# A vision tower's scan with two states of 64 channels on the partitions, scores in units of two heads, and another order of the work

## The chip, the cores and the metric

One core of a Trainium2 chip runs the kernel. The metric is the device time of one launch in microseconds; the time before is the median of three runs. The profile is of one further execution.

## What is computed

64 images go through a patch embedding, a selective scan (Mamba) block and an attention block with a gated low-rank part, each block followed by a layer norm of the sum with its input:

```python
def step(h, inp):
    dt, bt, ct, xt = inp
    a_bar = jnp.exp(dt[:, :, None] * a_mat)
    h = a_bar * h + dt[:, :, None] * bt[:, None, :] * xt[:, :, None]
    y = jnp.einsum('bn,bdn->bd', ct, h) + d_param * xt
...
h = tokens(x)                                   # 197 tokens of 192
h = _layernorm(h + mamba(h))                    # 384 channels, 16 states
h = _layernorm(h + attention(h))                # 12 heads of 16
```

In the attention block the queries, keys and values are a linear map plus the output of the two best of eight experts of rank 16, weighted by a softmax over their logits. All arithmetic is float32.

## The kernel before

**Tiling.** The images are taken in 32 pairs; a pair has T = 2 x 197 = 394 tokens, which lie along the free dimension, with channels on the partitions. The five engines run programs written by hand, joined by semaphores; the helper class `Order` counts what each has done. Five stages work at the same time on five successive pairs (`STAGE`): `e` (patches to tokens `hT`), `f` (front: the input projections `xz0` to `xz5`, convolution in `cv`, SiLU, step size `dt` by softplus, B and C), `s` (the scan), `a` (output projection, norm, gate, attention) and `z` (last projection, norm, output). So a letter in front of a name (`a s0`, `f bc`) is the stage. The middle of the program is a loop over two pairs (`program`).

**The scan.** 384 channels times 16 states are 48 groups of 128. With SR = 4, the 128 partitions hold 32 channels times 4 states; with NM = 4 sets of states and 12 channel groups the 48 groups are done in 24 steps of two. In each step k:

- GpSimd forms u = dtx * B (`term`, L542), two steps ahead;
- ScalarE forms the two decays exp(dt * A) in PSUM (`decay`, L620), one step ahead;
- VectorE does the two scans (`scan`, L841) and, a step later, multiplies both by C (`times_c`, L834);
- TensorE adds the states (`sums`, L1021): a 128x32 matrix of ones and zeros, `sumR`, sums the four states of each channel into 32 rows of the y bank. The two halves of two steps go to four groups of 32 columns, so there is one sum every SB = 2 steps. Every eight steps 128 channels are complete; the sum then starts with the `diagD` matmul (L1016), and VectorE multiplies by the gate z (`yz0`, `yz1`, `yz2`, L878). `yz2` of a pair is done in the first step of the next.

The u tiles are six buffers; GpSimd waits for the sum of the step six back. dt and dtx go through DRAM to be repeated over the states (`load_dt`, `load_dtx`), and so do B and C (`load_b`, `load_c`); the DMAs are issued by SyncE in a fixed order.

**What surrounds it.** Everything else is put between the steps by four tables, `PE_PLAN`, `ACT_PLAN`, `DVE_PLAN` and `POOL_PLAN`: step number to a list of works. On VectorE a step is scan(n, 0), times_c(n-1), scan(n, 1); works at n stand ahead of it, those at n.3 before the second scan, those at n.6 behind it. On ScalarE works at n stand behind decay(n+1, 0) and those at n.5 behind decay(n+1, 1). On TensorE works at n stand behind the sum of step n-2. Each engine goes through its list in order, so a work that has to wait holds up all behind it.

**Attention.** `out0`, `out1` are the output projection with the residual (L1079 to L1081), then `stats` and the aggregation on VectorE (L906, L911), ln and exp on ScalarE (`dev`, L710, L712), a small shift on VectorE (L914), the norm on ScalarE (`norm`, L718), transposes (`h1T`, L1089), gate logits and the experts' way down (`gate`, L1097 to L1102), the choice of two experts on VectorE (`gate1`, `gate2`, L924 to L953), their weights spread over the ranks by TensorE (`spread`, L1108), the product `aw` (L958), and q, k, v from h1 and aw (L1124 to L1127, L1115 to L1117). `raw` (L1057) is the projection of the step size to one number a token, written to all 128 rows of a bank at once; ScalarE's `abs` and `relu` read it (L668, L673).

The scores are computed twice. `s0` to `s5` (L1135) have queries on the partitions and give the row maxima (`max0` to `max5`, L963); a unit k is one image and four heads, four PSUM banks with a head each, and a head has 32 rows (`HSLOT`) of the array. `m` (L1143, L971) takes the maxima into q; `t0` to `t5` (L1153) are the scores transposed, `e` their exponentials (L755), `pv` the product with the values (L1163), `o` its copy (L763), `r` (L1171, L768, L770) the row sums' inverse. PSUM has two banks for decays, one for y, four (AB) for attention and one (FB) for the front, the patches and `pv`. A work waits in `free` until the last users of its banks are read. A unit of s or t takes all four AB banks:

```python
banks.update({w: set(range(AB, AB + NAB)) for w in wide})
```

Of the kernel before, what the change touches and what calls it, by code (L numbers as in the profile page):

```python
# [18 lines left out]
HSLOT = 32  # L19
# [12 lines left out]
SR = 4  # L32
# [46 lines left out]
class Order:  # L79
# [30 lines left out]
}  # L110
ACT_PLAN = {
# [6 lines left out]
}  # L118
DVE_PLAN = {
# [5 lines left out]
}  # L125
POOL_PLAN = {
    0: ["z on"], 10: ["f series"], 11: ["f small"], 13: ["f dt", "f dtx"],
# [14 lines left out]
def tower_kernel(nc, x, w_patch, pos, cls, b_patch, w_in, w_conv, w_proj_bc, w_proj_dt, w_dt, b_dt,  # L142
# [8 lines left out]
    with ctx:  # L151
# [3 lines left out]
        def sem(name):  # L155
# [8 lines left out]
        wbc_sb = sb("wbc_sb", [128, DC, 2 * NST])  # L164
        wraw_sb = sb("wraw_sb", [128, DC, 1])
# [31 lines left out]
        bcs = sb("bcs", [2 * NST, T])  # L197
# [7 lines left out]
        shift = [sb(f"shift{k}", [ROWS, NTILE]) for k in range(2)]  # L205
# [6 lines left out]
        gs = sb("gs", [ROWS, NTILE])  # L212
        aw = sb("aw", [128, T])
# [16 lines left out]
        scr = nc.dram_tensor("scr", (NPAIR, 2 * NST, T), fp32, kind="Internal").ap()  # L230
# [15 lines left out]
        s_scr = sem("s_scr")  # L246
        s_dts = sem("s_dts")
# [9 lines left out]
        SMALL = 2.0 ** -6  # L257
        embed_pe = sem("embed_pe")
# [30 lines left out]
        units = [(g, j) for j in range(HC) for g in range(G)]  # L289
        attn_pe = sem("attn_pe")  # L290
# [290 lines left out]
        def _(act):  # L581
# [52 lines left out]
            def front(f, what):  # L634
                fbank = PS[:, FB, 0:T]
                b = f.parity
                if what[:2] == "xz":
# [642 lines left out]
```

## Time and profile before

| | |
|---|---|
| median of three runs | 3774.64 us (3769.75 to 3809.54) |
| the profiled execution | 3787.76 us, span 3786.0 us |
| TensorE matmul busy | 2983.6 us, 79% |
| VectorE busy | 3123.6 us, 83% |
| ScalarE busy | 2119.4 us, 56% |
| GpSimd busy | 1741.4 us, 46% |
| mean granted TensorE clock | 0.895 |

Busy is time in which the engine has at least one instruction under way. The granted clock is a share of full speed: 1.0 is 2.4 GHz and 0.5 is 1.2 GHz. A float32 matmul is two records in the trace. Matmuls on separate rows or columns of the array overlap, so their mean duration times their count is far more than their busy time; what a group of them costs is read from its start to the start of the next. Instructions of VectorE overlap by some 0.09 us with the next.

### The profile page before, as it was taken

How to read it: one execution, taken by the hardware profiler on the slowest of the kernel's cores; microseconds unless marked ns; L12 is line 12 of the kernel's file. 1: busy time of each engine (PE TensorE's matmuls, PEld its weight loads, DVE VectorE, ACT ScalarE, POOL GpSimd, SP SyncE). 2: the span in 40 equal slices, each digit the busy share in tenths (PEclk: the TensorE clock that was granted, in tenths of full speed). 3: DMA queues.
4: the chain of work that ended last, by engine and by line, in shares of the span. 5: the costliest groups of instructions: out<-in, count | busy, mean ns of one | idle time of the engine just before them, and what ended most of it. 6: DMA issues, size and time to landing. Idle time of an engine off the chain costs nothing.

```text
span 3786.0 us, 65885 instructions
## 1 busy us (share of the span) xinstructions
PE 2983.6 (79%) x20096; PEld 1698.4 (45%) x20096; DVE 3123.6 (83%) x4380; ACT 2119.4 (56%) x3665; POOL 1741.4 (46%) x932
## 2 busy tenths in 40 slices
PE   5578887878787878878878787878878878888776
PEld 2234444444444444444444444444444444444444
DVE  3888889888888888888788888888888889788871
ACT  2455655565565565665555665565655565565542
POOL 1544445445444444544444444554544545444530
PEclk7789989989889998988989999998989989899886
DMA  4523334433334432334423334432324432333300
GB/s 135 125 72 86 76 89 107 108 85 79 83 77 108 107 81 76 86 81 107 108 77 80 82 86 107 107 91 74 93 70 103 108 98 75 86 78 93 90 4 7
DMA packets 202638, 330.06 MB, mean 87 GB/s; under 512 B 35484, under 2 KB 180956, under 8 KB 198108
## 3 DMA queue, kind: packets, MB, share of 16 engines
q1 hardware_dynamic: 198448, 322.66, 33.5%
q8 instruction: 185, 3.03, 0.3%
q10 hardware_dynamic: 3756, 2.33, 0.2%
q14 instruction: 249, 2.04, 0.2%
HBM read 261.92 MB, written 62.94 MB: 86 GB/s over the span
## 4 chain that ended last, share of the span: by engine, by line
PE 46%; DVE 25%; issue 16%; ACT 10%; ACTq 1%; DVEq 1%; SPq 1%; POOL 0%; DMA 0%; POOLq 0%
DVE u L841 11%; DVE u L834 5%; PE PS L1030 4%; PE PS L1135 4%; PE PS L1021 3%; PE PS L1057 3%; PE PS L1079 3%; DVE mpad L963 3%; ACT region L755 2%; PE PS L1124 2%; DVE cv L862 2%; PE PS L1171 2%; PE PS L1125 2%; PE PS L1127 2%; PE PS L1048 2%
## 5 line engine op out<-in xcount | busy, mean ns | idle before, releaser
L542 POOL TENSOR_TENSOR u<-dtxr,Bb 128x788 f32<-128x788 f32 x768 | 1354.0, 1763 | 1726.4 <-DVE u L834 1376.4
L841 DVE TENSOR_TENSOR_SCAN u<-PS,u 128x394 f32<-128x394 f32 x1536 | 1456.9, 964 | 63.2 <-issue 30.8
L620 ACT ACTIVATE PS<-dtr,negA 128x392 f32<-128x392 f32 x1536 | 899.1, 591 | 994.4 <-DVE u L841 955.2
L834 DVE TENSOR_TENSOR u<-u,Cb 128x788 f32<-128x788 f32 x768 | 787.4, 1025 | 0.3 <-DMA Cb<-scr 0.3
L963 DVE TENSOR_REDUCE mpad<-PS 99x8 f32<-99x1576 f32 x192 | 345.4, 1799 | 127.2 <-PE PS L1135 127.2
L1021 PE MATMUL PS<-u,sumR 128*32 128x394 f32 x3072 | 357.8, 539 | 6.3 <-DVE u L834 6.3
L1135 PE MATMUL PS<-kh,q 32*99 32x197 f32 x3072 | 194.0, 370 | 191.4 <-DVE mpad L963 134.2
L1153 PE MATMUL PS<-q,kh 32*99 32x197 f32 x3072 | 196.4, 374 | 147.1 <-ACT region L755 87.7
L755 ACT ACTIVATE region<-PS 99x1576 f32<-99x1576 f32 x192 | 282.6, 1472 | 43.9 <-PE PS L1153 43.1
L1135 PEld LDWEIGHTS PS<-kh,q 32*99 32x99 f32 x3072 | 124.5, 172 | 297.3 <-DVE mpad L963 114.8
L862 DVE SCALAR_TENSOR_TENSOR cv<-xpad,conv_sb,cv 128x394 f32<-128x394 f32 x288 | 179.2, 631 | 86.5 <-ACT cv L631 76.8
L1153 PEld LDWEIGHTS PS<-q,kh 32*99 32x99 f32 x3072 | 128.3, 178 | 258.8 <-ACT region L755 144.8
L1057 PE MATMUL PS<-xs,wraw_sb 128*128 128x394 f32 x192 | 130.1, 847 | 114.9 <-ACT xs L659 114.9
L1048 PE MATMUL PS<-hT,win_sb 128*128 128x394 f32 x320 | 160.6, 588 | 75.1 <-ACT sz L652 33.1
L1163 PE MATMUL PS<-region,va 99*32 99x197 f32 x3072 | 172.8, 343 | 33.5 <-DVE hT L851 17.7
L1030 PE MATMUL PS<-region,wpatch_sb 128*128 128x392 f32 x384 | 167.6, 597 | 25.5 <-ACT bcs L693 13.0
L1124 PE MATMUL PS<-hcat,wqk_sb 128*128 128x394 f32 x384 | 174.9, 538 | 5.6 <-DVE mpad L963 5.6
L1079 PE MATMUL PS<-wout_sb,sz 128*99 128x192 f32 x768 | 150.0, 332 | 24.3 <-DVE sz L878 20.6
L1125 PE MATMUL PS<-hcat,wqk_sb 65*128 65x394 f32 x384 | 161.8, 502 | 0.0
L1127 PE MATMUL PS<-aw,wqk_sb 128*128 128x394 f32 x384 | 160.5, 499 | 0.0
L1021 PEld LDWEIGHTS PS<-u,sumR 128*32 128x32 f32 x3072 | 69.2, 112 | 192.2 <-issue 162.0
L547 POOL TENSOR_TENSOR o<-o,hcat 128x1182 f32<-128x1182 f32 x32 | 86.1, 2690 | 142.0 <-ACT hcat L770 142.0
(132 smaller groups left out, 4681.4 us busy)
## 6 DMA issues: line engine op xcount, KB each, us to landing
dtr<-dts SPq DMA_DIRECT2D x384, 197.0 KB, 4.5
dtxr<-dxs SPq DMA_DIRECT2D x384, 197.0 KB, 5.2
region<-in_x_dram SPq DMA_DIRECT2D x32, 1176.0 KB, 5.2
Bb<-scr SPq DMA_DIRECT2D x512, 49.2 KB, 3.4
Cb<-scr SPq DMA_DIRECT2D x512, 49.2 KB, 3.8
dts<-dt SPq DMA_DIRECT2D x32, 591.0 KB, 3.0
dxs<-dtx SPq DMA_DIRECT2D x32, 591.0 KB, 4.0
hdump<-hT SPq DMA_DIRECT2D x32, 394.0 KB, 2.7
```

The costliest lines, as they stand in the source:

```text
L542: TT(u[k % NU][:], dtxr[:, g:g + 2, :], Bb[:, m:m + 1, :].to_broadcast([128, 2, T]), ALU.mult).then_inc(input_term, u_done.step(k))
L620: A(images(PS[:, EB + i, 0:T])[:, :, 1:], images(dtr[:, SR * c + h + i, :])[:, :, 1:], ACT.Exp, scale=negA[:, c, h + i, m:m + 1]).then_inc ...
L755: A(pT[k % 2].rearrange("p h k t -> p h (k t)"), PS[0:ROWS, AB:AB + NAB, 0:T], ACT.Exp, scale=SCALE).then_inc(attn_act, a_act.step(what))
L834: TT(u[k % NU][:], u[k % NU][:], Cb[:, m:m + 1, :].to_broadcast([128, 2, T]), ALU.mult).then_inc(c_applied, hc_done.step(k))
L841: V.tensor_tensor_scan(u[k % NU][:, i, :], PS[:, EB + i, 0:T], u[k % NU][:, i, :], 0.0, ALU.mult, ALU.add).then_inc(scanned, h_done.step(( ...
L862: STT(acc, xpad[:, c, :, j:j + LTOK], conv_sb[:, c, j:j + 1], acc, ALU.mult, ALU.add).then_inc(done, order.step(f"conv{c}{j}"))
L963: V.reduce_max(mpad[:, 2 * g:2 * g + 2, 128 * j:128 * j + 128].rearrange("p t (h d) -> p h t d", d=HSLOT)[:, :, :, HD], PS[0:ROWS, AB:AB + ...
L1021: last = MM(PS[SD * (h + i):SD * (h + i + 1), YB, 0:T], sumR[:], u[kk % NU][:, i, :], start=False, stop=(k % SPC == SPC - 1))
L1030: last = MM(PS[:, FB, 0:TP], wpatch_sb[:, k, 0:128], xin[:, k, :], start=(k == 0), stop=(k == KP - 1))
L1079: MM(dst, y[b][:, j, cols(t)], wout_sb[:, j, :], start=(j == 0), stop=False)
L1135: last = MM(PS[0:ROWS, AB + i, qt * LTOK:(qt + 1) * LTOK], q[rows, j, cols(2 * g + qt)], kh[rows, j, g * LTOK:(g + 1) * LTOK], start=True, ...
L1153: last = MM(PS[0:ROWS, AB + i, kt * LTOK:(kt + 1) * LTOK], kh[rows, j, cols(2 * g + kt)], q[rows, j, g * LTOK:(g + 1) * LTOK], start=True, ...
```

## The change

- SR = 2: the partitions hold 64 channels times 2 states, NM = 8, six channel groups, again 24 steps of two groups (two channel groups at one set of states). SB becomes 1: each step has a sum of its own, two matmuls of 64 columns. `dtr` and `dtxr` halve, `Bb` and `Cb` double; a load takes two DMAs instead of four.
- Scores in units of one image and two heads (`halves`), twelve s, max, t and e, with two of the four banks each, even units one pair, odd units the other. `pv` and `o` stay at six.
- `raw` is no longer a matmul of its own: it is a 33rd column of the B and C weights, goes with `bcs` to DRAM and comes back to all partitions in `rawb`, which `abs` and `relu` read.
- The norm is a `tensor_scalar` on VectorE (subtract the mean, times the inverse deviation) that replaces ScalarE's operation and its shift; the last norm's shift goes to GpSimd, in two operations.
- The choice of experts works on the logits less their maximum instead of the probabilities, with two operations fewer; the softmax's sum and inverse come behind it.
- All four tables are new.

```diff
-SR = 4
+SR = 2
...
 PE_PLAN = {
-    5: ["a h1T", "a gate", "f xz5"], 6: ["f raw"], 8: ["a spread", "a q0"], 9: ["a k1", "a k0", "a q1"],
...
+    0: ["f xz1"], 1: ["f xz2", "a out0", "a out1", "f xz3"], 2: ["f xz4", "a h1T", "f xz5", "a gate"],
+    3: ["z proj0", "z proj1"], 4: ["f bc"], 5: ["a spread", "a k1", "a q1", "a k0", "a q0"], 6: ["a s0"],
...
 ACT_PLAN = {
-    23.5: ["e xz0", "a e5", "a o4", "a o5", "a r"],
...
+    0: ["f xz1"], 1: ["f xz2"], 2: ["f xz3"], 2.5: ["a dev", "f xz4"], 3: ["a h1T"], 3.5: ["f xz5"],
+    4: ["a gate", "f silu"], 4.5: ["f bc"], 5: ["z dev"], 5.5: ["z fin"], 6: ["a q1"], 7: ["a k0", "a k1"],
...
+    11.5: ["f lp"], 12: ["f large", "a k2"], 13: ["a q2", "a v1"], 13.5: ["e xz0"], 14.5: ["a e0"],
...
 DVE_PLAN = {
-    0.6: ["a yz2"], 2.3: ["a stats0"], 2.6: ["a stats1", "f conv1"], 3: ["f conv2"], 4.6: ["a shift"],
...
+    1.3: ["a yz2"], 1.6: ["f conv1"], 3.3: ["a stats0", "a stats1"], 4: ["a norm", "f conv2"],
+    4.6: ["a gate1"], 5.3: ["a gate2", "z res", "z stats"], 6: ["a aw"], 9: ["a max0"], 9.6: ["a max3"],
...
 POOL_PLAN = {
-    0: ["z on"], 10: ["f series"], 11: ["f small"], 13: ["f dt", "f dtx"],
+    3: ["z on"], 4: ["z shift"], 10: ["f series"], 11: ["f small"], 12: ["f dt"], 14: ["f dtx"],
...
+        halves = [(g, j, hp) for g, j in units for hp in range(2)]
...
-        banks.update({w: set(range(AB, AB + NAB)) for w in wide})
+        banks.update({w: {AB + 2 * (int(w[1:]) % 2), AB + 2 * (int(w[1:]) % 2) + 1} for w in wide})
...
+                    src = f.of(scr)[2 * NST:2 * NST + 1, :]
...
+                    sp.dma_start(rawb[:], src.partition_broadcast(128)).then_inc(s_raw, 16)
...
-                    g, j = units[int(what[1:])]
+                    g, j, hp = halves[int(what[1:])]
                     free(a, what)
                     pe.wait_ge(attn_act, a_act.last(a, [f"q{j}", f"k{j}"]))
                     for qt in range(2):
-                        for i in range(HPC):
+                        for i in (2 * hp, 2 * hp + 1):
...
+                if what == "norm":
                     dve.wait_ge(attn_act, a_act.count(a, "ln1"))
...
+                    for t in range(NTILE):
+                        TS(h1[a.parity][:, t, 0:EMB], PS[0:ROWS, bank(f"out{t // 2}"), (t % 2) * EMB:(t % 2 + 1) * EMB],
+                           mv[0][:, t, 0:1], rs[0][:, t:t + 1], ALU.subtract, ALU.mult).then_inc(attn_dve, a_dve.step(f"norm{t}"))
...
-                    V.reduce_sum(gs[:], ee, AX.X).then_inc(attn_dve, a_dve.step("gs"))
...
+                            STT(cand, src, 0.0, rev_sb[:], ALU.is_ge, ALU.mult).then_inc(attn_dve, a_dve.step("gc0"))
```

**TensorE, the scores.** The rows below are the scores (`PS<-kh,q`) and the state sums (`sumR`) with what stands between them, before the change; `x8` are eight matmuls, `u0` to `u5` the buffers of the steps.

```order
L1135 MATMUL PS<-kh,q 99x197 x8
L1057 MATMUL PS<-xs0,wbc_sb 32x394 x3
L1135 MATMUL PS<-kh,q 99x197 x8
L1021 MATMUL PS<-u4,sumR 32x394 x2
L1021 MATMUL PS<-u5,sumR 32x394 x2
L1135 MATMUL PS<-kh,q 99x197 x8
L1030 MATMUL PS<-region,wpatch_sb 128x392 x6
```

And the same engine from the first score on, changed:

```order
L1046 MATMUL PS<-u4,sumR 64x394 x2
L1159 MATMUL PS<-kh,q 99x197 x4
L1046 MATMUL PS<-u5,sumR 64x394 x2
L1159 MATMUL PS<-kh,q 99x197 x4
L1046 MATMUL PS<-u0,sumR 64x394 x2
L1138 MATMUL PS<-wv_sb,hcat 99x192
```

Units of eight became units of four, a sum of two buffers at a time became one for each, and the first scores moved ahead of the values.

**TensorE, from the way down to the spread.** Before, with `wraw_sb` the raw projection's weights and `id_sb,region` the spread:

```order
L1101 MATMUL PS<-hcat,wdown_sb 128x394
L1102 MATMUL PS<-hcat,wdown_sb 128x394
L1048 MATMUL PS<-hT,win_sb 128x394
L1049 MATMUL PS<-hT,win_sb 128x394
L1057 MATMUL PS<-xs0,wraw_sb 128x394 x3
L1021 MATMUL PS<-u4,sumR 32x394 x2
L1021 MATMUL PS<-u5,sumR 32x394 x2
L1108 MATMUL PS<-id_sb,region 128x99 x4
```

Changed, with `wo_sb,o` the last projection of the pair before:

```order
L1124 MATMUL PS<-hcat,wdown_sb 128x394
L1125 MATMUL PS<-hcat,wdown_sb 128x394
L1046 MATMUL PS<-u1,sumR 64x394 x2
L1090 MATMUL PS<-wo_sb,o 99x192 x12
L1046 MATMUL PS<-u2,sumR 64x394 x2
L1080 MATMUL PS<-xs0,wbc_sb 33x394 x3
L1046 MATMUL PS<-u3,sumR 64x394 x2
L1131 MATMUL PS<-id_sb,region 128x99 x4
```

The raw projection is gone from ahead of the spread; the last projection and B and C stand there instead, and `xz5` went ahead of the gate.

**VectorE, the end of a pair and the start of the next.** Scans read `u<-PS,u`; `cv` is the first convolution, `sz<-PS,sz` the product with z (`yz2`). Before:

```order
L862 SCALAR_TENSOR_TENSOR cv<-xpad,conv_sb,cv 128x394 x3
L841 SCALAR_TENSOR_TENSOR u<-PS,u 128x394
L834 TENSOR_TENSOR u<-u,Cb 128x788
L841 SCALAR_TENSOR_TENSOR u<-PS,u 128x394
L878 TENSOR_TENSOR sz<-PS,sz 128x394
L841 SCALAR_TENSOR_TENSOR u<-PS,u 128x394
```

Changed:

```order
L884 SCALAR_TENSOR_TENSOR cv<-xpad,conv_sb,cv 128x394 x3
L863 SCALAR_TENSOR_TENSOR u<-PS,u 128x394
L856 TENSOR_TENSOR u<-u,Cb 128x788
L863 SCALAR_TENSOR_TENSOR u<-PS,u 128x394 x2
L856 TENSOR_TENSOR u<-u,Cb 128x788
L900 TENSOR_TENSOR sz<-PS,sz 128x394
```

One more scan and one more multiplication stand ahead of `yz2`.

## Rows read from the trace of the kernel before

**Rows 1.** The page: engines' busy time, and the chain that ended last by engine

```profile
PE 2983.6 (79%) x20096; PEld 1698.4 (45%) x20096; DVE 3123.6 (83%) x4380; ACT 2119.4 (56%) x3665; POOL 1741.4 (46%) x932
...
PE 46%; DVE 25%; issue 16%; ACT 10%; ACTq 1%; DVEq 1%; SPq 1%; POOL 0%; DMA 0%; POOLq 0%
```

**Rows 2.** Windows: us, busy time by engine, granted clock, DMA share, GB/s

```profile
1990.00:2102.13 112.13, 91.06 (x648) 52.79 (x649) 97.14 (x138) 66.61 (x117) 54.77 (x29) 0.94 0.36 90
400.00:1521.00 1121.00, 905.85 (x6188) 518.88 (x6180) 963.04 (x1349) 650.65 (x1126) 538.34 (x287) 0.91 0.35 88
...
2030.00:2032.00 2.00, 2.00 (x4) 1.04 (x4) 1.46 (x2) 1.28 (x1) 0.00 (x0) 0.50 0.00 0
```

**Rows 3.** Timeline of VectorE: start, us, line, tiles, [idle before <-releaser]

```profile
179.76 0.57 DVE L878 TENSOR_TENSOR sz<-PS,sz 128x394 f32<-128x394 f32 x1 [0.78 <-PE PS L1021]
...
2004.55 3.80 DVE L862 SCALAR_TENSOR_TENSOR cv<-xpad,conv_sb,cv 128x394 f32<-128x394 f32 x6
...
2089.02 1.84 DVE L841 TENSOR_TENSOR_SCAN u<-PS,u 128x394 f32<-128x394 f32 x2
...
2091.66 1.83 DVE L841 TENSOR_TENSOR_SCAN u<-PS,u 128x394 f32<-128x394 f32 x2
...
3673.19 0.57 DVE L878 TENSOR_TENSOR sz<-PS,sz 128x394 f32<-128x394 f32 x1 [3.89 <-PE PS L1021]
```

**Rows 4.** Who waited for whom, whole span: us in total, times, longest

```profile
DVE mpad L963 <- PE PS L1135: 127.2, 161, 10.7
...
DVE sz L878 <- PE PS L1021: 105.1, 34, 7.1
DVE aw L958 <- PE PS L1108: 104.5, 32, 5.3
...
DVE cv L862 <- ACT cv L631: 76.8, 32, 6.0
...
DVE st L906 <- PE PS L1081: 26.1, 30, 3.6
```

**Rows 5.** Groups of instructions: count, busy us, mean ns, idle before, releasers

```profile
L620 ACT ACTIVATE PS<-dtr,negA 128x392 f32<-128x392 f32 x1536 | 899.1, 591 | 994.4 <-DVE u L841 955.2 <-issue 23.7 <-DMA dtr<-dts 14.1
...
L963 DVE TENSOR_REDUCE mpad<-PS 99x8 f32<-99x1576 f32 x192 | 345.4, 1799 | 127.2 <-PE PS L1135 127.2
...
L1153 PE MATMUL PS<-q,kh 32*99 32x197 f32 x3072 | 196.4, 374 | 147.1 <-ACT region L755 87.7 <-DVE q L971 58.3
L1135 PE MATMUL PS<-kh,q 32*99 32x197 f32 x3072 | 194.0, 370 | 191.4 <-DVE mpad L963 134.2 <-ACT q L742 33.1 <-ACT va L738 24.1
...
L906 DVE BATCH_NORM_STATS2 st<-PS 99x6 f32<-99x192 f32 x128 | 39.8, 352 | 26.5 <-PE PS L1081 26.1
...
L897 DVE SCALAR_TENSOR_TENSOR shift<-mv,rs 99x4 f32<-99x4 f32 x32 | 30.1, 940 | 0.6 <-ACT rs L700 0.6
```

**Rows 6.** Timeline of TensorE in that pair, columns as in rows 3

```profile
2006.14 4.14 PE L1067 MATMUL PS<-wo_sb,o 128*99 128x192 f32 x24
...
2028.97 3.83 PE L1057 MATMUL PS<-xs,wraw_sb 128*128 128x394 f32 x6 [3.57 <-ACT xs L659]
...
2034.50 0.85 PE L1124 MATMUL PS<-hcat,wqk_sb 128*128 128x394 f32 x2
...
2036.61 0.87 PE L1021 MATMUL PS<-u,sumR 128*32 128x394 f32 x8
...
2064.66 4.22 PE L1030 MATMUL PS<-region,wpatch_sb 128*128 128x392 f32 x12
...
2070.76 0.87 PE L1021 MATMUL PS<-u,sumR 128*32 128x394 f32 x8
2071.57 0.93 PE L1135 MATMUL PS<-kh,q 32*99 32x197 f32 x16
2072.42 2.20 PE L1035 MATMUL PS<-region,wpatch_sb 128*64 128x392 f32 x12
2074.55 1.24 PE L1143 MATMUL PS<-id_sb,mpad 99*128 99x99 f32 x12
```

More of the change, by code:

```diff
@@ L458, in part @@
                     if a:
-                        left = a_pe.count(a, "out1")
+                        left = a_pe.last(a, ["out0", "out1"])
                         sp.wait_ge(attn_pe, left)
@@ L463, in part @@
                     sp.dma_start(hR[:], src).then_inc(s_hr, 16)
+                if f:
+                    dst = f.of(scr)
+                    ready = f_act.count(f, "bc")
+                    sp.wait_ge(front_act, ready)
+                    sp.dma_start(dst, bcs[:]).then_inc(s_scr, 16)
+                    src = f.of(scr)[2 * NST:2 * NST + 1, :]
+                    written = f.times(16, 16)
+                    taken = f_act.last(f.plus(-1), [f"abs{DC - 1}", f"relu{DC - 1}"]) if f.has(-1) else None
+                    if f.has(-1):
+                        sp.wait_ge(front_act, taken)
+                        apart(sp)
+                    sp.wait_ge(s_scr, written)
+                    sp.dma_start(rawb[:], src.partition_broadcast(128)).then_inc(s_raw, 16)
                 if z:
@@ L650, in front @@
                         if f.has(-2):
-                            act.wait_ge(attn_pe, a_pe.count(f.plus(-2), "out1"))
+                            act.wait_ge(attn_pe, a_pe.last(f.plus(-2), ["out0", "out1"]))
                         A(sz[b][:, m - DC, :], fbank, ACT.Copy).then_inc(front_act, f_act.step(what))
@@ L663, in front @@
                 if what == "abs":
-                    act.wait_ge(front_pe, f_pe.count(f, "raw"))
+                    act.wait_ge(s_raw, f.times(16, 16))
                     if f.has(-1):
@@ L712, in attn @@
                     A(rs[0][:], rs[0][:], ACT.Exp, scale=-0.5).then_inc(attn_act, a_act.step("ln1"))
-                if what == "norm":
-                    if a.has(-2):
-                        act.wait_ge(end_dve, z_dve.count(a.plus(-2), "res1"))
-                    act.wait_ge(attn_dve, a_dve.count(a, "shift"))
-                    for t in range(NTILE):
-                        A(h1[a.parity][:, t, 0:EMB], PS[0:ROWS, bank(f"out{t // 2}"), (t % 2) * EMB:(t % 2 + 1) * EMB],
-                          ACT.Identity, scale=rs[0][:, t:t + 1],
-                          bias=shift[0][:, t:t + 1]).then_inc(attn_act, a_act.step(f"norm{t}"))
                 if what == "h1T":
@@ L760, in attn @@
                     act.wait_ge(attn_pe, a_pe.count(a, f"pv{k}"))
-                    if k == 0 and a.has(-1):
+                    if a.has(-1):
                         act.wait_ge(end_pe, z_pe.count(a.plus(-1), "proj1"))
@@ L907, in attn @@
                     if k == 1:
-                        dve.wait_ge(attn_dve, a_dve.count(a, f"st{NTILE - 1}"))
+                        dve.wait_ge(attn_dve, a_dve.last(a, [f"st{t}" for t in range(NTILE)]))
                         apart(dve)
@@ L1140, in attn @@
                         free(a, f"m{j}")
-                        pe.wait_ge(attn_dve, a_dve.last(a, [f"max{k}" for k, (_, jj) in enumerate(units) if jj == j]))
+                        pe.wait_ge(attn_dve, a_dve.last(a, [f"max{k}" for k, (_, jj, _) in enumerate(halves) if jj == j]))
                         for t in range(NTILE):
@@ L1146, in attn @@
                 if what[0] == "t":
-                    g, j = units[int(what[1:])]
+                    g, j, hp = halves[int(what[1:])]
                     free(a, what)
@@ L1150, in attn @@
                     for kt in range(2):
-                        for i in range(HPC):
+                        for i in (2 * hp, 2 * hp + 1):
                             rows = slice(HSLOT * i, HSLOT * (i + 1))
@@ L1159, in attn @@
                     free(a, what)
-                    pe.wait_ge(attn_act, a_act.last(a, [f"e{k}"] + [f"v{t}" for t in range(NTILE)]))
+                    pe.wait_ge(attn_act, a_act.last(a, [f"e{2 * k}", f"e{2 * k + 1}"] + [f"v{t}" for t in range(NTILE)]))
                     for kt in range(2):
```

133 lines of the change are left out of this document (72 added, 61 removed), and 26 rows, old and new, of tables (ACT_PLAN, DVE_PLAN, PE_PLAN).

## The prediction

> **What bounds the kernel now.** I read the page first. VectorE is busy 83% of the span and TensorE 79%; no other engine comes near. Yet the chain that ended last runs 46% through TensorE, 25% through VectorE and 16% through issue [rows 1]. So neither engine is a bound alone: both are in-order queues, and the time is VectorE's work plus the places where it stands still for TensorE. The reader is to see there that the share of busy time names the wrong engine by itself.
>
> Next the windows: one pair of images is 112.13 us long, with VectorE busy for 97.1 and TensorE for 91.1; over ten pairs VectorE has 963 of 1121 us (96.3 per 112.1) at a mean granted clock of 0.91 [rows 2]. From the timeline the last product with z of the first pair is at 179.76 and that of the last pair at 3673.19, so the 31 periods between them average (3673.19 - 179.76)/31 = 112.7 us [rows 3]. The other 292 us are filling and draining. I predict the period and leave the ends alone.
>
> Then the waits of VectorE by group [rows 4]: 127.2 us before the score maxima, 105.1 before the product with z, 104.5 before `aw`, 76.8 before the first convolution, 26.1 before the statistics. Together 439.6 us, over 32 pairs 13.7 us a pair. They are all waits on TensorE, the first convolution's through ScalarE's copy of `xz0`.
>
> **The waits that go.** Score maxima: today a score unit fills all four banks, so TensorE can't write the next before the maximum is read, and the two engines take turns. With two heads and two banks a unit, the next is written while this one is reduced. Product with z (`yz2`): it asks for the last sum of the states behind the swaps and an `xz` matmul; moved from step 0.6 to 1.3 it has a scan and a multiplication more in front. `aw`: TensorE runs the raw projection in front of the spread, and waited 3.57 us for SiLU there; that projection is gone, and two products, the statistics and a scan stand between the weights and `aw`. Convolution: ScalarE took `xz0` at step 23.5, now at 13.5. I cost these five waits at nothing left, -13.7 us, and put what is late next into the terms below.
>
> **VectorE's own work.** The two tiny shifts go: 940 ns each in their row [rows 5], less the 0.09 us by which neighbours overlap, -1.8 (half to GpSimd, which has the time). The gate loses two operations out of 17, each on 99x32 and shorter than the statistics' 0.35, -0.4. The norm comes over from ScalarE: four operations on 99x192 from PSUM, for which the statistics row, same shape and source, says 352 ns, some 0.30 net [rows 5]: +1.2. Bounds: 0.2 and 0.57 each, the first the data alone, the second the duration of a product with z [rows 3]. Maxima: twelve instead of six. The row of 1576 elements has 1799 ns, that of 192 has 352; between them 788 elements take 0.97, or 0.88 net, against 1.71 net: 12 x 0.88 - 6 x 1.71 = +0.3. Sum: -0.7, so VectorE's floor stays near 96 us a pair.
>
> **TensorE's work.** This is where the change costs. Today a sum covers two steps: four matmuls on four groups of 32 columns. From its start to the next instruction it is 0.81 us (2070.76 to 2071.57 in [rows 6]). After, each step has its own sum: two matmuls of 64 columns. The nearest row is the second patch matmul, 128x64 in twos: three rounds in 2.13 us, 0.71 a round (2072.42 to 2074.55 in [rows 6]). A single round also pays for entering and leaving, as today's does. I take 0.8 a sum: 24 x 0.8 - 12 x 0.8 = +9.6 (low end 0.71: +7.4).
> Scores: today eight matmuls of 32 rows, four side by side, 0.85 (2071.57 to 2072.42 in [rows 6]). A half has four matmuls, two side by side and still two rounds deep. No row shows one. Low end: half the time, 0.43, if neighbouring halves fill each other's rows. High end: 0.85, as the depth sets it. The sum's rows lean to the depth (four side by side cost what two cost in the patch rows), so I take 0.85 and give back some where two halves stand next to each other: twelve s and twelve t, +10.2 at most, about +9 taken.
> The raw projection was 3.83 us [rows 6] at a granted 0.50 [rows 2], the lower level, and would be 2.0 at the full one: -2.0. In all +16 to +18. At a mean of 0.91 some (1 - 0.91)/0.5 x 112 = 20 of TensorE's 91.1 us are at the lower level, so the full-clock work goes from about 80 to 97, against VectorE's 96.
>
> On the scores the Trainium skill has a rule ("TensorE: Matmul & The Clock Gate", section "Measured speedup vs the span model"): tiles side by side take about the time of one matmul plus 4 ns a tile, so a pack that holds half as many saves nothing. By that rule a half costs the 0.85 of a whole; and the sum would be the one taken below; if cost went with the work, a half would be 0.43 and the time near rival B's. The rule speaks against the change, and the trace's 0.81 against 0.71 agrees in kind for column groups, but no row shows it for two row groups.
>
> **What comes back.** TensorE has no slack between the transposes of h1 and the first t. In the changed order it does there, by [rows 6]: bc 2.0 (the raw one at the full level), projections 4.0 (twelve matmuls of 192, 0.33 each), six k and q at 2.1, from 2034.50 to 2036.61, 12.6; xz5, down and xz0, each two thirds of such a k, 4.2; one diagonal, a third, 0.7; first patches with one v pair, 2064.66 to 2070.76, 6.1, the other v pair 2.0; second patches 2.1; the transposes of m 1.2 for twelve records, by which h1's eight are 0.8, the spread's eight 0.8 and the gate's sixteen 1.6; twelve s 10.2; ten sums 8.0. Together 56.3 us. VectorE's work in the same stretch is its 95.6 less what stands outside: thirteen steps of 2.64 (two scans and a multiplication, 2089.02 to 2091.66), 34.3; two convolutions 3.8; two products with z 1.0; statistics 1.7; the norm 1.2 [rows 3, 5]. That leaves 53.6. Handing over between engines, some ten times 0.2, adds 2 to TensorE's path, and gate and down run at the lower level after a spell of waiting, as the raw projection did: +1.4. So VectorE waits 56.3 + 2 + 1.4 - 53.6 = 6.1 us in it, mostly at the gate, the residual, `aw` and the first maximum.
> In the first steps ScalarE's `xz3` at step 2 stands ahead of `decay(3,1)`. TensorE gives xz3 only behind out0 and out1 (twenty matmuls of 192, 6.6) and its own 1.4, 8.7 us after yz2 with the rest of xz2; with ScalarE's two copies and the decay (0.59 each, [rows 5]) scan(3,1) can start at 10.4, and VectorE arrives at 8.9 (two steps, a convolution, the statistics): 1.5 more.
> Total that comes back: 7.6 us. From t to the next yz2 TensorE has twelve t, six value products, thirteen sums, a diagonal, the swaps and xz1, some 29.5 us, VectorE 31, so VectorE leads there, with 1 us to spare.
> The DMA side I cost at nothing: B and C double in bytes, dt and dtx halve, no wait on a load is among VectorE's [rows 4], and the loads go out at the same steps as before. The new read of the raw row goes out some 5 us ahead of ScalarE's step 8. If that cover is gone it costs the queue behind it, two scans, under 2 us a pair.
>
> **The sum.** -13.7 - 0.7 + 7.6 = -6.8 us a pair, a period of 106. Over 31 periods -211. The profiled execution took 3787.8, 1.8 over its span of 3786.0 and 0.35% over the median shown, 3774.6. 3787.8 - 211 = 3577; times 3774.6/3787.8, 3564, say 3565.
>
> **The rivals.**
> A, the forecast: 106 a pair, 3565. Own range 3490 to 3680: the stall term between 5 and 11. Chance 0.50.
> B, halves side by side and a fast clock: neighbouring halves overlap, TensorE's stretch falls by 5 and no longer leads. Back come 2 or 3 us, the period is 101, 3787.8 - 31 x 11.7 = 3425, at the median's level 3413. For it: whole groups run side by side in the rows today; against it: only six times do two halves stand side by side. Chance 0.16.
> C, little change: TensorE runs the stretch at the low level for 10 us more, as its mean of 0.91 over ten pairs against the 0.94 of the pair I read lets one expect for some. That is +5 on the stretch: period 110 to 112, 3690 to 3765. Chance 0.18, about half of it within 1%.
> D, slower: TensorE becomes the bound. Its 91.1 us busy keep their slow spells, and on them come 9.6 + 10.2 - 3.8 = +16, so 107; what it can't fill is the chain yz2, out, statistics, norm, transposes, gate, in which it idles for 7 to 9 us whatever the order. Period 115, +2.3 x 31 = +71, 3846 at the median's level; with 118, 3940. It decides from the point where busy plus that idle passes 112.7. For it: a sum and a half score that cost their whole. Against it: of the 21 us a pair that it idles, (191.4 + 147.1)/32 = 10.6 stand before the two kinds of scores [rows 5], where the halves give it a second pair of banks. Chance 0.16.
>
> **How the numbers follow.** The time is A's. The range 3430 to 3830 takes in A and C, most of B and the nearer half of D. About 1% is what a measurement of this kernel tells from no change, 3737 to 3812. Faster: A, B and half of C, less 0.01 for A's far end, 0.74; within 1%: half of C and what D and A have there, 0.11; slower: the rest of D, 0.15.
>
> **What would show it.** Right: maxima's waits below 40 us in all; waits before yz2 and the convolution near nothing; VectorE busy per pair 95 to 97; sums of 64 columns 0.75 to 0.85 to the next instruction; the half scores near 0.85; TensorE over 90% busy; the new waits at gate, residual, aw and first maximum of 1 to 2 us each. Wrong: a half score at 0.45 (then B), TensorE without gaps and VectorE waiting before every maximum (then D), or scans waiting for decays all along the pair, which would mean that ScalarE's new order and not TensorE leads.

## The result, and the profile after

The changed kernel takes 3456.1 us (median of four runs, 3447.4 to 3464.5) against 3778.9 for the kernel before on the same chip: a ratio of 0.9115, with a 95% interval of 0.9059 to 0.9172 (the ratio is worked out over all the runs; the quotient of the two medians, 0.915, lies within that interval). The profiled execution took 3464.5 us, its span is 3462.7. The page of the changed kernel, engines and chain, beside [rows 1]:

```profile
PE 3189.0 (92%) x19904; PEld 1796.9 (52%) x19904; DVE 3093.7 (89%) x4571; ACT 2084.1 (60%) x3717; POOL 1733.0 (50%) x996
...
PEclk8799999999999999999999999999999999999887
...
PE 68%; DVE 15%; issue 8%; ACT 6%; POOL 1%; ACTq 1%; DMA 1%; DVEq 0%; SPq 0%; POOLq 0%
```

TensorE has passed VectorE in share, and now carries two thirds of the chain. The windows give the price of a pair. The first answer is of the kernel before, from its first to its last product with z (the ends of that stretch are in [rows 3]); the second is the same stretch of the changed kernel, with the two rows that bound it; then ten pairs, and the stretch from the transposes of h1 to the first t of the pair traced in the middle:

```profile
179.76:3673.19 3493.43, 2812.48 (x19352) 1610.33 (x19352) 2995.77 (x4186) 2022.28 (x3496) 1668.94 (x892) 0.91 0.34 87
```

```profile
174.40:3360.30 3185.90, 3024.03 (x19168) 1708.54 (x19168) 2962.75 (x4372) 1988.61 (x3557) 1659.13 (x952) 0.97 0.32 90
...
400.00:1521.00 1121.00, 1066.18 (x6773) 601.53 (x6773) 1044.56 (x1528) 705.16 (x1264) 593.28 (x340) 0.98 0.33 94
1932.70:1988.84 56.14, 55.80 (x310) 32.80 (x308) 52.74 (x85) 35.09 (x62) 28.34 (x17) 1.00 0.12 43
```

```profile
174.40 0.56 DVE L900 TENSOR_TENSOR sz<-PS,sz 128x394 f32<-128x394 f32 x1
...
1930.99 0.98 DVE L863 TENSOR_TENSOR_SCAN u<-PS,u 128x394 f32<-128x394 f32 x1 [1.25 <-ACT PS L646]
...
1947.90 0.56 DVE L983 TENSOR_TENSOR aw<-hcat,PS 128x394 f32<-128x394 f32 x1 [1.26 <-PE PS L1131]
...
1957.46 0.98 DVE L988 TENSOR_REDUCE mpad<-PS 99x4 f32<-99x788 f32 x1 [0.49 <-PE PS L1159]
...
3360.30 0.57 DVE L900 TENSOR_TENSOR sz<-PS,sz 128x394 f32<-128x394 f32 x1 [0.98 <-PE PS L1046]
```

Divide both stretches by their 31 periods: the period went from 112.7 to 102.8 us. VectorE's work in it went from 96.6 to 95.6 (2995.77/31, 2962.75/31), its idle time from 16.1 to 7.2, TensorE's busy time from 90.7 to 97.5, the granted clock from 0.91 to 0.97. Of the 323 us that the span lost, 31 x 9.92 = 307 are in the periods and 16 in the two ends. In the stretch that I had summed, TensorE is busy for 55.80 of 56.14 us at the full clock.

The waits of VectorE in the changed kernel, beside [rows 4]:

```profile
DVE u L863 <- ACT PS L646: 61.2, 66, 4.6
DVE mpad L988 <- PE PS L1159: 60.0, 127, 8.6
DVE u L863 <- issue: 47.1, 25, 4.5
DVE region L906 <- PE PS L1090: 40.0, 6, 31.7
DVE aw L983 <- PE PS L1131: 31.7, 30, 1.3
...
DVE st L925 <- PE PS L1104: 13.3, 10, 3.6
...
DVE cv L884 <- ACT cv L657: 5.9, 2, 3.0
...
DVE sz L900 <- PE PS L1046: 1.0, 1, 1.0
```

The five groups that made 439.6 us before are 60.0 + 1.0 + 31.7 + 5.9 + 13.3 = 111.9 now. TensorE's timeline in that pair, columns as in [rows 6]:

```profile
1955.69 0.88 PE L1046 MATMUL PS<-u,sumR 128*64 128x394 f32 x4
1956.50 0.91 PE L1159 MATMUL PS<-kh,q 32*99 32x197 f32 x8
1957.34 0.88 PE L1046 MATMUL PS<-u,sumR 128*64 128x394 f32 x4
...
1968.54 0.94 PE L1159 MATMUL PS<-kh,q 32*99 32x197 f32 x16
1969.41 0.93 PE L1041 MATMUL PS<-xs,diagD 128*128 128x394 f32 x2
...
1998.91 1.12 PE L1177 MATMUL PS<-q,kh 32*99 32x197 f32 x16
1999.96 0.88 PE L1187 MATMUL PS<-region,va 99*32 99x197 f32 x16
```

From start to start a sum takes 0.81, a half score alone 0.84, and two neighbouring halves, whose sixteen records stand in one row, 0.87 together (1968.54 to 1969.41), or 1.05 where the second came a little late (1998.91 to 1999.96).

### The profile page after: what moved, and what is told of

Its sections match the earlier page's. It is cut to its first block, busy times and chain, and to the rows that moved or that the text cites. A ratio compares the mean times of both kernels' runs of the same rounds, so it can differ in the third digit from the quotient of the medians.

```text
span 3462.7 us, 65483 instructions
## 1 busy us (share of the span) xinstructions
PE 3189.0 (92%) x19904; PEld 1796.9 (52%) x19904; DVE 3093.7 (89%) x4571; ACT 2084.1 (60%) x3717; POOL 1733.0 (50%) x996
## 4 chain that ended last, share of the span: by engine, by line
PE 68%; DVE 15%; issue 8%; ACT 6%; POOL 1%; ACTq 1%; DMA 1%; DVEq 0%; SPq 0%; POOLq 0%
PE PS L1046 11%; PE PS L1159 8%; DVE u L863 7%; PE PS L1148 4%; PE PS L1177 4%; PE PS L1090 4%; PE PS L1102 4%; PE PS L1151 4%; ACT PS L646 4%; PE PS L1149 4%; PE PS L1055 3%; DVE u L856 3%; PE PS L1073 2%; DVE cv L884 2%; PE PS L1074 2%
## 5 line engine op out<-in xcount | busy, mean ns | idle before, releaser
L560 POOL TENSOR_TENSOR u<-dtxr,Bb 128x788 f32<-128x788 f32 x768 | 1321.5, 1721 | 1205.8 <-DVE u L856 1044.3
L863 DVE TENSOR_TENSOR_SCAN u<-PS,u 128x394 f32<-128x394 f32 x1536 | 1449.6, 962 | 119.2 <-ACT PS L646 61.2
L1046 PE MATMUL PS<-u,sumR 128*64 128x394 f32 x3072 | 716.3, 534 | 137.7 <-DVE u L856 107.0
L856 DVE TENSOR_TENSOR u<-u,Cb 128x788 f32<-128x788 f32 x768 | 759.0, 988 | 1.1 <-DMA Cb<-scr 1.0
L988 DVE TENSOR_REDUCE mpad<-PS 99x4 f32<-99x788 f32 x384 | 364.1, 969 | 61.3 <-PE PS L1159 60.0
L1046 PEld LDWEIGHTS PS<-u,sumR 128*64 128x64 f32 x3072 | 164.6, 138 | 431.6 <-issue 256.6
L775 ACT ACTIVATE region<-PS 99x788 f32<-99x788 f32 x384 | 315.7, 824 | 48.2 <-PE PS L1177 47.9
L1159 PE MATMUL PS<-kh,q 32*99 32x197 f32 x3072 | 302.1, 348 | 12.0 <-DVE mpad L988 6.3
L1159 PEld LDWEIGHTS PS<-kh,q 32*99 32x99 f32 x3072 | 201.8, 161 | 170.7 <-issue 121.1
L1177 PE MATMUL PS<-q,kh 32*99 32x197 f32 x3072 | 278.4, 355 | 7.0 <-ACT region L775 1.1
L1177 PEld LDWEIGHTS PS<-q,kh 32*99 32x99 f32 x3072 | 182.2, 166 | 157.2 <-ACT region L775 82.3
L884 DVE SCALAR_TENSOR_TENSOR cv<-xpad,conv_sb,cv 128x394 f32<-128x394 f32 x288 | 217.8, 756 | 14.2 <-ACT cv L657 5.9
L678 ACT ACTIVATE sz<-PS 128x394 f32<-128x394 f32 x96 | 47.9, 499 | 191.4 <-PE PS L1074 191.4
```

The costliest lines, as they stand in the source:

```text
L560: TT(u[k % NU][:], dtxr[:, g:g + 2, :], Bb[:, m:m + 1, :].to_broadcast([128, 2, T]), ALU.mult).then_inc(input_term, u_done.step(k))
L775: A(pT[k % 2][:, 2 * hp:2 * hp + 2].rearrange("p h k t -> p h (k t)"), PS[0:ROWS, AB + 2 * hp:AB + 2 * hp + 2, 0:T], ACT.Exp, scale=SCALE) ...
L856: TT(u[k % NU][:], u[k % NU][:], Cb[:, m:m + 1, :].to_broadcast([128, 2, T]), ALU.mult).then_inc(c_applied, hc_done.step(k))
L863: V.tensor_tensor_scan(u[k % NU][:, i, :], PS[:, EB + i, 0:T], u[k % NU][:, i, :], 0.0, ALU.mult, ALU.add).then_inc(scanned, h_done.step(( ...
L988: V.reduce_max(mpad[:, 2 * g:2 * g + 2, 128 * j:128 * j + 128].rearrange("p t (h d) -> p h t d", d=HSLOT)[:, 2 * hp:2 * hp + 2, :, HD], PS ...
L1046: last = MM(PS[SD * (h + i):SD * (h + i + 1), YB, 0:T], sumR[:], u[kk % NU][:, i, :], start=False, stop=(k % SPC == SPC - 1))
```

## The experiments

Each ratio is against the kernel before, run on the same chip; the changed kernel's is 0.9115. Differences in microseconds between two experiments are differences of medians, many of them taken on different chips; where they are small, the intervals of the ratios decide.

**1. Four states of 32 channels again, the rest of the change left in.**

```diff
-SR = 2
+SR = 4
```

> The changed kernel with SR = 4 again, all tables as changed: a sum every two steps instead of every step. Each sum costs 0.81 us either way, so TensorE does 12 x 0.81 = 9.7 us a pair less. Theory 1 (TensorE's stretch from the transposes to t still leads in the changed kernel): VectorE's waits for TensorE, 1.9 us a pair before the maxima, 1.0 before aw and 0.3 before q, mostly go, 2 to 3 us a pair, 3360 to 3400 us. Theory 2 (VectorE leads, TensorE's 99% of a pair is cover): within 0.5% of the changed kernel, 3440 to 3475 us. Theory 3 (two states buy something of their own: u buffers free a step earlier, fewer and larger loads): slower, above 3490 us.

Measured: 3793.8 us, 0.9975 (0.9941 to 1.0010). The third theory: the whole gain is gone, though TensorE has only half as many sums to make. The rows of this kernel name something that my prediction had left out, GpSimd's product with B (L560), VectorE's with C (L856) and a gate operation (L953):

```profile
L560 POOL TENSOR_TENSOR u<-dtxr,Bb 128x788 f32<-128x788 f32 x768 | 1384.0, 1804 | 1643.1 <-PE PS L1046 1002.9 <-DVE u L856 621.8 <-DMA Bb<-scr 15.9
L856 DVE TENSOR_TENSOR u<-u,Cb 128x788 f32<-128x788 f32 x768 | 964.9, 1256 | 0.5 <-DMA Cb<-scr 0.5
...
L953 DVE SCALAR_TENSOR_TENSOR gk<-gk,rev_sb 99x32 f32<-99x32 f32 x32 | 51.9, 1620 | 0.0
```

The same of the changed kernel:

```profile
L560 POOL TENSOR_TENSOR u<-dtxr,Bb 128x788 f32<-128x788 f32 x768 | 1321.5, 1721 | 1205.8 <-DVE u L856 1044.3 <-PE PS L1046 146.4 <-DMA Bb<-scr 10.3
L856 DVE TENSOR_TENSOR u<-u,Cb 128x788 f32<-128x788 f32 x768 | 759.0, 988 | 1.1 <-DMA Cb<-scr 1.0
...
L953 DVE SCALAR_TENSOR_TENSOR gk<-gk,rev_sb 99x32 f32<-99x32 f32 x32 | 5.9, 183 | 0.0
```

With four states one sum covers two steps, so the buffer `u` of the even step comes free only behind the odd one. GpSimd then waits 1002.9 us for sums instead of 146.4. Of the 331 us by which the span grew, VectorE's busy time has 256, and two of its operations 964.9 + 51.9 - 759.0 - 5.9 = 252 of them: its products become longer, more than its waits do. Not all of them: the median product takes 956 ns and the longest 2561, in the changed kernel 953 and 1700. Two experiments test that from both sides.

**2. Four states, with each step's sum issued and signalled by itself.** The counts in the waits follow.

```diff
-            n_done = Order(range(NSTEP // SB))
+            n_done = Order(range(NSTEP))
-                first = k - SB + 1
+                first = k
-                    if p and k % SB == SB - 1:
+                    if p:
```

> The changed kernel with four states of 32 channels again, but each step's sum issued and signalled by itself instead of two steps together, so that a buffer of u comes free as early as with two states. TensorE issues as many columns for the sums as with two states. Theory R (the release: with four states GpSimd's product of an even step waits for the sum of the next step too, 1002.9 us of such waits, comes late and then runs beside VectorE's products, which take 1.26 us instead of 0.99): nearly all of it comes back, 3450 to 3520, GpSimd's waits for the sums under 250 us and the product with C near 0.99 us. Theory L (something else in the layout of four states, its tables or its transfers of four bands, makes the steps dearer): 3650 to 3800, the product stays above 1.15 us.

Measured: 3436.2 us, 0.9055 (0.9030 to 0.9079). All of it comes back. Its rows:

```profile
L560 POOL TENSOR_TENSOR u<-dtxr,Bb 128x788 f32<-128x788 f32 x768 | 1321.5, 1721 | 1180.5 <-DVE u L856 1012.9 <-PE PS L1046 147.4 <-DMA Bb<-scr 12.2
...
L856 DVE TENSOR_TENSOR u<-u,Cb 128x788 f32<-128x788 f32 x768 | 755.6, 984 | 0.2 <-DMA Cb<-scr 0.2
```

**3. Two states as in the change, but the buffer released in couples.**

```diff
-                    pool.wait_ge(state_summed, n_done.count(p, (k - NU) // SB))
+                    pool.wait_ge(state_summed, n_done.count(p, (k - NU) // 2 * 2 + 1))
```

> The changed kernel with two states, but GpSimd's product of a step waits for the sum of the second step of its couple, as it did with four states; nothing else is changed. Theory R: most of the 338 us between two and four states goes, 3650 to 3800, GpSimd waits some 1000 us for the sums and VectorE's product with C takes over 1.15 us. Theory L: within 30 us of the changed kernel, 3440 to 3490.

Measured: 3702.9 us, 0.9751 (0.9718 to 0.9783), with 873.3 us of waits for sums and a product with C of 1216 ns. The diff shows one of two places; the wait on the pair before is changed alike. One wait, moved by a step in every second step, costs 247 us, and VectorE's busy time has 220 of them (3313.4 - 3093.7). The theory of the release holds both ways. The granted clock is lower in both slow kernels (0.886 in experiment 1, 0.935 here, for 0.961 of the changed kernel); what that costs by itself was not separated. The timelines of this kernel, VectorE first and GpSimd behind, show how:

```profile
2012.82 2.55 DVE L856 TENSOR_TENSOR u<-u,Cb 128x788 f32<-128x788 f32 x1
2015.29 0.97 DVE L988 TENSOR_REDUCE mpad<-PS 99x4 f32<-99x788 f32 x1
...
2024.10 0.98 DVE L863 TENSOR_TENSOR_SCAN u<-PS,u 128x394 f32<-128x394 f32 x1 [0.72 <-POOL u L560]
2024.99 2.57 DVE L856 TENSOR_TENSOR u<-u,Cb 128x788 f32<-128x788 f32 x1
```

```profile
2010.17 1.72 POOL L560 TENSOR_TENSOR u<-dtxr,Bb 128x788 f32<-128x788 f32 x1 [8.55 <-PE PS L1046]
2011.84 2.69 POOL L588 TENSOR_TENSOR dt<-dt,cv 128x1182 f32<-128x1182 f32 x1
2014.49 2.45 POOL L560 TENSOR_TENSOR u<-dtxr,Bb 128x788 f32<-128x788 f32 x1
...
2024.03 2.71 POOL L591 TENSOR_TENSOR dtx<-dt,xs 128x1182 f32<-128x1182 f32 x1
```

GpSimd waited 8.55 us for a sum, so its `dt` ran until 2014.53, beside VectorE's product of 2012.82. That product took 2.55 us: the 1.71 until GpSimd's operation ended, and then about the 0.86 that it takes alone (0.95, less the 0.09 by which neighbours overlap). The product at 2024.99 did the same beside `dtx`: 1.75 until 2026.74, and 0.82 more. GpSimd's next operation took 2.45 instead of 1.72, as it had to wait in turn. The scan at 2024.10, which reads PSUM and one SBUF operand, ran beside `dtx` in its usual 0.98. The page "SBUF — State Buffer" of the Trainium skill, section "SBUF: two separate sides", calls this an exclusive lock: a VectorE operation with two SBUF inputs and a GpSimd operation that reads SBUF take turns by whole instructions. The trace agrees, for these two products within 0.04 us.

**4. The kernel before with two states alone.**

```diff
-SR = 4
+SR = 2
```

> The kernel before with SR = 2 alone: whole units, the old order. Theory 1 (the gain of two states comes in any order, from the earlier release of u): GpSimd waited 331 us for the sums before and VectorE's product with C took 1.03 us, so 24 of those products times 0.04 and a part of the waits, -30 to -100 us: 3680 to 3770. Theory 2 (two states only fit the new order: here TensorE's dearer sums, +9.6 us in a pair, push the units later): 3800 to 3950.

Measured: 4036.5 us, 1.0649 (1.0608 to 1.0690): the second theory, and beyond its range. Its waits, beside [rows 4]:

```profile
DVE mpad L963 <- PE PS L1135: 326.8, 159, 10.6
DVE sz L878 <- PE PS L1021: 171.9, 57, 7.8
DVE aw L958 <- PE PS L1108: 86.9, 32, 6.0
```

GpSimd waits 42.1 us for sums instead of 331.4, and VectorE's busy time falls from 3123.6 to 3087.5. But the sums' own busy time goes from 357.8 to 754.1, and in the old order they push the scores and the last product with z back: +199.6 and +66.8 us of waits. The dearer sums are the cost that my rival D named, here in the old order. But TensorE isn't the full engine that D expected: it is busy for 83% of the span, VectorE for 77%.

**5. The kernel before with half score units and pairs of banks alone**, in the places of its whole units; each unit's name in the plans becomes two.

```diff
+        halves = [(g, j, hp) for g, j in units for hp in range(2)]
-        banks.update({w: set(range(AB, AB + NAB)) for w in wide})
+        banks.update({w: {AB + 2 * (int(w[1:]) % 2), AB + 2 * (int(w[1:]) % 2) + 1} for w in wide})
```

> The kernel before with the scores alone cut in halves, each with two of the four banks; in the tables each unit is replaced in its place by its two halves, all else (four states, raw projection, norm on ScalarE, order) as before. The two halves of a unit are neighbours on TensorE, so they cost it no more. Theory 1 (halves are the gain): the 127 us of waits before the maxima and part of TensorE's 191 and 147 us before the scores go, 3 to 5 us a pair, 3620 to 3690 us. Theory 2 (the order is the gain, halves alone leave the alternation because both halves of a unit are asked for together): within 1% of before, 3740 to 3810 us.

Measured: 3839.8 us, 1.0110 (1.0038 to 1.0182). The waits before the maxima fell from 127.2 to 78.0 us, those before the product with z rose from 105.1 to 139.1, and TensorE's busy time from 2983.6 to 3186.3. The second theory holds, a little above its range: halves without the new order gain nothing. But my expectation had a step wrong. It said that the two halves of a unit, being neighbours, cost TensorE no more than the unit; its busy time grew by (3186.3 - 2983.6)/32 = 6.3 us a pair. Of the six couples of first scores in one traced pair one takes 0.87 us, the others 1.04 to 2.45.

**6. The changed kernel with halves that still claim all four banks.**

```diff
-        banks.update({w: {AB + 2 * (int(w[1:]) % 2), AB + 2 * (int(w[1:]) % 2) + 1} for w in wide})
+        banks.update({w: set(range(AB, AB + NAB)) for w in wide})
```

> The changed kernel, but each half unit of scores claims all four banks in the table of banks (it still writes two). Theory 1 (the gain is that TensorE writes one half while the other is reduced): TensorE and VectorE take turns twelve times, the waits before the maxima grow from 60 us to over 200 us, neighbours no longer run side by side, and the time is 3700 us or more. Theory 2 (the gain is the order: yz2, xz0, aw and the raw projection moved): 3480 to 3560 us.

Measured: 4573.9 us, 1.2007 (1.1915 to 1.2099), with this in its waits:

```profile
DVE mpad L988 <- PE PS L1159: 677.3, 276, 8.6
DVE u L863 <- ACT PS L646: 427.1, 272, 5.1
```

TensorE and VectorE take turns twelve times where they took turns six times. So the new order stands on the second pair of banks.

**7. Neighbouring halves put apart.** First everywhere, then for the second scores alone:

```diff
-    8: ["a v0", "a s1", "a s2"], 9: ["e patch0", "a s5", "a s4"],
+    8: ["a s1", "a v0", "a s2"], 9: ["a s5", "e patch0", "a s4"],
...
-    15: ["a pv0", "a t3", "a t4"],
+    15: ["a t3", "a pv0", "a t4"],
```

> The changed kernel with another TensorE instruction put between the two halves wherever two stand side by side (s1 s2, s5 s4, s10 s11, t3 t4, t7 t6, t11 t10). Nothing else moves by more than one place. Theory 1 (two neighbouring halves run in the time of one, 0.87 against 1.68, and TensorE leads): TensorE has 4 us a pair more, of which the three pairs of s lie in the leading stretch, 2 to 2.4 us; 3500 to 3540 us. Theory 2 (TensorE does not lead, or neighbours do not overlap): within 0.5%, 3440 to 3475 us.

> The changed kernel with the second half scores t3, t4 and t7, t6 and t11, t10 no longer neighbours (a value product or a step between them); the first scores stay as they are. Theory N (neighbouring halves run at once on the array, 0.87 us for two instead of 1.69): three couples lose up to 0.8 us each, 32 pairs times 2.4 is 77 us at most, and in a row in which TensorE is busy for 94% of the time most of it shows: 3500 to 3540. Theory S (in this row ScalarE's exponentials, not TensorE, set the pace there): within 20 us of the changed kernel, 3440 to 3480.

The first gave 3824.4 us, 1.0053 (1.0026 to 1.0080), but it is no clean test: `s1` ahead of `v0` makes TensorE wait for a maximum with `v0` behind it. TensorE's weight loads for the first scores wait 115.5 us for maxima instead of 24.0; VectorE's waits before the maxima are 274.6 us, those for ScalarE's decays 185.2. What it shows is how narrow the order is: a few swaps cost the whole gain. The second gave 3483.5 us, 0.9177 (0.9143 to 0.9211), between the ranges of both theories. In the traced pair the second scores have one couple instead of three (`t6` and `t9`, neighbours now) and take 1.7 us more; TensorE's busy time rose by (3235.8 - 3189.0)/32 = 1.5 a pair. So the overlap is real. That it is on the path is not shown: the median is 27.4 us higher, 0.9 a pair, but the interval overlaps that of the changed kernel (0.9059 to 0.9172).

**8. A loop body of four pairs instead of two.**

```diff
-            with engine.Fori(2, (NPAIR - 2) // 2) as j:
-                it(j, 0)
-                it(j, 1)
+            with engine.Fori(1, NPAIR // 4 - 1) as j:
+                for s in range(4):
+                    it(j, s)
```

> The changed kernel with a loop body of four pairs instead of two: 6 passes instead of 13, so 7 boundaries fewer. Theory B (the pause at a boundary, 3.9 us in the chain of waits, and TensorE's 1.2 GHz for some 10 us behind it are paid in full): 7 times 3.9 to 7 times 8, ratio 0.901 to 0.905 against the kernel before. Theory C (the pause is code that has to come in, and a body twice as long brings as many of them, or the engines catch up): within 10 us of the changed kernel, ratio 0.909 to 0.914.

**9. ScalarE's copies of xz3 behind the decays of step 2.**

```diff
-    2: ["f xz3"], 2.5: ["a dev", "f xz4"],
+    2.5: ["f xz3", "a dev", "f xz4"],
```

> The changed kernel with ScalarE's two copies of xz3 moved behind the decays of the step, so that decay(3,1) no longer waits for them: my term of 1.5 us in a pair, 1.25 in the changed trace. Theory X (the term is paid on the path): 32 times 1.0 to 1.3, 30 to 40 us, ratio 0.901 to 0.904. Theory Y (the scan's wait only moves: TensorE, busy 94% of the pair, sets the pace, and xz4 and xz5 leave their bank later): ratio 0.908 to 0.918.

The loop body: 3419.7 us, 0.9005 (0.8956 to 0.9054), theory B, at the lower edge of its range. xz3: 3434.7 us, 0.9041 (0.9004 to 0.9078), at theory X's upper edge and just outside theory Y's range; but this interval and that of the changed kernel (0.9059 to 0.9172) overlap a little, so the gain is likely and not quite clear of noise. The waits of the scans in the two, in that order (in the changed kernel they are 61.2 for ScalarE and 47.1 of issue):

```profile
DVE u L863 <- ACT PS L646: 53.0, 62, 4.6
...
DVE u L863 <- issue: 20.1, 17, 3.7
```

```profile
DVE u L863 <- issue: 47.6, 25, 4.5
DVE u L863 <- ACT PS L646: 35.6, 36, 4.6
```

Each edit took what it aimed at: 27.0 us of pauses at 7 boundaries (3.9 each; the medians differ by 36.4, 5.2 each, and the granted clock of the profiled execution rises from 0.961 to 0.972, which fits TensorE's spell at 0.51 behind a boundary, shown below, coming less often), and 25.6 us of waits for decays.

**10. The long loop body with other changes.** First with experiment 2, then with experiment 9.

> Four states of 32 channels with each step's sum by itself, and the loop body of four pairs, to beat both kernels. Under theory B and the 0.9055 of the former alone: 0.896 to 0.900. Under theory C: 0.903 to 0.908.

> The changed kernel with the loop body of four pairs and with ScalarE's copies of xz3 behind the decays, to beat both kernels. If the two gains are in different places and add up (0.9005 and 0.9041 against 0.9115 alone): 0.891 to 0.896. If the earlier xz3 only filled what the boundaries had delayed: 0.899 to 0.902.

Measured: 3418.0 us, 0.8996 (0.8947 to 0.9044), and 3421.0 us, 0.9024 (0.8989 to 0.9059), beside the range for gains that don't add. All three kernels with the long body lie within each other's intervals, so neither single sums with four states nor the earlier decay adds anything measurable to it. In the last one the waits for ScalarE (61.2 to 30.6) and of issue (47.1 to 20.5) are both down, and those before the maxima rose to 67.0. The windows of the last one:

```profile
400.00:1521.00 1121.00, 1074.02 (x6866) 609.38 (x6864) 1064.88 (x1571) 718.71 (x1288) 599.11 (x344) 0.99 0.33 95
```

VectorE is busy for 95% of these ten pairs and TensorE for 96%. Why the two gains don't add was not taken further; that both engines are nearly full speaks for it, and is argued only.

## Why the prediction was right, and which terms were mis-sized

The time, 3456 us, is in the range and on the side forecast, 109 us below the 3565 named and 34 below A's own range. It lies between A and B, and nearer to B, which had 3413 and a period of 101 for the 102.8 measured, where A had 106. So A's mechanism stood and its size was off by 3.2 us a pair: 2.8 in what comes back and 0.4 in VectorE's own work. By terms, per pair:

**The waits that go: direction right, size too large.** I put all 13.7 us of the five waits at nothing. They fell to 3.5, so 10.2 went. The maxima kept 60.0 us in all where I had said below 40; `aw` kept 31.7. But I had also put what would be late next into what comes back, so this term is judged with the third.

**VectorE's own work: right.** -0.7 forecast, -1.1 measured. The half maxima took 969 ns for the 970 worked out, the norm 465 ns where the nearest row had said 352, inside the bounds given. The two shifts are 2 x 0.85 = 1.7 and not 1.8, a slip of 0.1. Their 940 ns were no work of that size: in the kernel before, such a shift takes from 155 to 1074 ns, and the one that starts at 2013.54 takes 1.01 us, until GpSimd's product (2012.81 to 2014.53) ends.

**TensorE's work: prices right, the overlap too small.** Sums took 0.81 for 0.8, a half score 0.84 for 0.85. Worked out as in the prediction, the full-clock work is 97.5 - (1 - 0.97) x 102.8 = 94.4 us for the 97 forecast. The rule of the Trainium skill's page "TensorE: Matmul & The Clock Gate", section "Measured speedup vs the span model", that I weighed there, makes a pack with half the tiles save nothing, and the trace agrees (0.84 for the 0.85 of a whole). Of the scores I had taken "about +9"; from start to start the 24 halves of the traced pair take 16.5 us (8.7 the first scores, where the stretch had 10.2, and 7.8 the second), so +6.3, which is the difference to 94.4. That is B's overlap, in part: of the six couples three take 0.87, the others 1.05, 1.19 and 1.57.

**What comes back: the step that was mis-sized.** I had 7.6. Measured are 4.8: the 3.5 left of the five waits, and 1.3 by which VectorE's other idle time grew (16.1 - 13.7 = 2.4 before, 7.2 - 3.5 = 3.7 after; the scans' waits for decays alone went from 28.3 to 61.2 us in all). Of my 7.6, 6.1 were in the stretch from the transposes of h1 to the first t. There TensorE's work was 55.8 for my 56.3, and the stretch 56.1 for my 59.7. The 2 us for handing over between engines, an estimate without a row behind it, were at most 0.3 (56.14 - 55.80), and the 1.4 for gate and down at the lower clock did not come, as the row of that stretch has 1.00. VectorE's waits in it, as far as its rows show them, are 2.7 for the 6.1; where I had named 1 to 2 us each, they are 1.26 before `aw`, 0.49 before the first maximum and none before the gate and the residual. The other 1.5, for xz3 ahead of decay(3,1), was 1.25 in the trace; with it taken away (experiment 9) the span was 34 us shorter, 1.1 a pair. All told VectorE's idle time fell by 8.9 us a pair where the forecast was 6.1 (13.7 less 7.6).

**The ends: 292 us held unchanged, measured 277.** The period gives 307 of the 323 us, the ends the other 16.

**The rivals.** B had the clock right (0.98 over ten pairs), the overlap in part and the period nearly, but the stretch fell to 56.1 only, and TensorE still leads there. C asked for 10 us more at the lower clock in the stretch; the traced pair has one such spell, behind the loop's boundary and outside the stretch:

```profile
1912.00:1922.00 10.00, 6.99 (x15) 2.95 (x14) 6.90 (x9) 3.09 (x7) 3.44 (x2) 0.51 0.30 75
```
A boundary comes with one pair in two, and the mean over ten pairs is 0.98. D's dearer sums are real (experiment 4: +6.5% in the old order); in the new order TensorE had a place for them.

**What the prediction did not contain** is what two states are for. I priced their cost, twelve more sums, and saw no gain in them. Experiments 1 to 3 show it: in the new order GpSimd must have its buffer back a step earlier, or its operations run beside VectorE's and lock them out, 247 us in experiment 3, 338 in experiment 1. In the old order the same rule of release cost less: GpSimd waited 331.4 us for sums and the product with C took 1025 ns in the mean. That I came out near was in part luck: with two states each step has its own sum. Had the change kept four states and one sum for two steps, the same working would have left out the 9.6 us of dearer sums and named a larger gain, for a kernel that gains nothing (0.9975). Neither the two states alone (1.065) nor the halves alone (1.011) gain; in the new order single sums gain with two states (0.9115) as with four (0.9055), and the bank pairs are needed (1.2007 without). The new order with whole units, and single sums in the old order with four states, were not tried.

## What to carry to other kernels

When one signal covers two steps, ask which buffer comes back a step late and what then runs beside what: a product that grows from 0.99 to 1.26 us in the mean, with no wait shown before it, is a wait in disguise. Changes that cost more than they give alone can be what makes another one work, so price them together, in the order in which they will stand. And sum a full engine's stretch from start-to-start times without adding for hand-overs: where other work was queued, they cost 0.3 of 56 us here.

## What the runs showed of the hardware that was not expected

A gate operation on 99x32 elements takes 0.18 us, and 1.52 in the mean (48.7/32) in experiment 3, where it stands beside GpSimd: the one that started at 2082.81 there took 1.71, until GpSimd's product (2082.16 to 2084.48) ended. Its time is then what is left of GpSimd's operation. Four score matmuls of 32 rows in the upper two row groups, into their own pair of banks, run at once with the four of the lower two when nothing stands between them and neither has to wait (0.87 us for 0.84 + 0.84, three of six couples; in the one that took 1.57 the second half waited for ScalarE's copy of v). And a pass of the loop costs about 5 us here by the medians, 3.9 of it a pause of VectorE; by the intervals of the ratios it is anything from 2 to 10.
